# A two-layer graph convolution: counting steps moved between layers, the product put between the halves of the sums, an earlier wait for the first gathers

**Profiler page.** One profiled execution on the slowest core, in us unless ns is written; L12 is line 12 of the kernel. 1 busy time (PEld: TensorE's weight loads), 2 busy tenths in 40 slices (PEclk: granted clock), 3 DMA queues, 4 the chain that ended last, 5 costly groups with the idle time before them and its releaser, 6 DMA issues. The chain is left out here.

```text
span 1122.8 us, 33831 instructions
## 1 busy us (share of the span) xinstructions
PE 826.2 (74%) x13162; PEld 760.5 (68%) x13162; DVE 976.8 (87%) x2390; ACT 742.4 (66%) x2763; POOL 810.8 (72%) x813
## 2 busy tenths in 40 slices
PE   0688578887888887777773767678788777776765
PEld 0587356787788876776672767677677766666765
DVE  8889888999999997877773569999899999999997
ACT  2312245988998997777771457776677677867674
POOL 8277775777777777777755777777777777777771
PEclk9999867898998989888886679998898989999997
DMA  9997211322322322222233244445444443444434
GB/s 207 198 289 282 56 28 42 83 70 66 82 67 66 82 68 69 68 67 57 68 68 92 52 83 89 88 95 116 94 85 88 95 95 76 95 95 97 85 75 66
DMA packets 148692, 105.09 MB, mean 94 GB/s; under 512 B 115768, under 2 KB 128760, under 8 KB 147836
## 3 DMA queue, kind: packets, MB, share of 16 engines
q1 hardware_dynamic: 123176, 71.17, 23.9%
q0 software_dynamic: 25216, 32.50, 17.2%
q10 hardware_dynamic: 212, 0.42, 0.1%
HBM read 58.92 MB, written 45.11 MB: 93 GB/s over the span
## 5 line engine op out<-in xcount | busy, mean ns | idle before, releaser
L849 POOL DMA_INDIRECT c_rows<-table,k_row_i x394 | 380.0, 964 | 136.0 <-issue 118.9
L849 POOL DMA_INDIRECT k_rows<-table,k_row_i x346 | 348.6, 1008 | 114.2 <-issue 103.9
L908 PEld LDWEIGHTS c_out<-k_wcat,c_uvt 128*128 128x128 f32 x1516 | 209.4, 219 | 85.9 <-ACT c_uvt L990 54.1
L908 PE MATMUL c_out<-k_wcat,c_uvt 128*128 128x64 f32 x1516 | 215.1, 303 | 71.1 <-ACT c_uvt L990 68.9
L981 ACT ACTIVATE c_sum<-c_sum,k_xh 128x64 f32<-128x64 f32 x762 | 163.8, 307 | 143.5 <-DVE c_sum L1200 143.5
L1141 DVE TENSOR_SCALAR c_sel<-k_place,k_grid 128x512 bf16<-128x512 f16 (+1 forms) x788 | 244.6, 379 | 0.0
L882 PE MATMUL c_sum<-c_rows,c_sel 128*128 128x64 bf16 x4701 | 169.0, 202 | 42.9 <-DVE c_rows L1151 41.3
L882 PEld LDWEIGHTS c_sum<-c_rows,c_sel 128*128 128x128 bf16 x4701 | 165.5, 104 | 47.0 <-issue 45.6
L968 ACT ACTIVATE c_own<-k_xh 128x64 f32<-128x64 f32 x762 | 195.2, 387 | 0.0
L882 PE MATMUL c_sum<-c_yr,c_sel 128*128 128x64 bf16 x1567 | 177.6, 206 | 1.6 <-DVE c_lo L1171 1.5
L882 PE MATMUL c_sum<-c_rest,c_sel 128*128 128x64 bf16 x1567 | 176.6, 207 | 0.0
(11 more groups left out here) (210 smaller groups left out, 1222.6 us busy)
## 6 DMA issues: line engine op xcount, KB each, us to landing
table<-c_y SPq DMA_DIRECT2D x47, 384.0 KB
out<-c_y SPq DMA_DIRECT2D x47, 256.0 KB, 2.6
c_res<-in_x SPq DMA_DIRECT2D x46, 256.0 KB
table<-k_xh SPq DMA_DIRECT2D x4, 1820.0 KB
c_rows<-table,k_row_i POOLq DMA_INDIRECT x394
k_rows<-table,k_row_i POOLq DMA_INDIRECT x346
table<-k_xh SPq DMA_DIRECT2D x1, 3575.0 KB
table<-k_xh SPq DMA_DIRECT2D x1, 1040.0 KB
```

Of the source, the lines that this page charges most:

```text
L849: nc.gpsimd.indirect_dma_start(out=rows[:, b % RING, i], out_offset=None, in_=tables[l], in_offset=bass.IndirectOffsetOnAxis(ap=k.row_i[:, ...
L908: last = nc.tensor.matmul(out_bank(g)[:, n, :], uvt[:, g % 2, n, :], weights, start=True, stop=True)
```

**Timings so far.**

- time, median of 3 runs: 1125.55 us (1123.38 to 1126.1)
- the profiled execution's own time: 1124.4 us
- its span in the profile: 1122.8 us
- busy: VectorE (DVE): 976.8 us, 87%
- busy: TensorE matmul (PE): 826.2 us, 74%
- busy: GpSimd (POOL): 810.8 us, 72%
- busy: ScalarE (ACT): 742.4 us, 66%
- mean granted TensorE clock: 0.885
- first and last gather of layer one: 119.7 and 581.2 us
- first and last gather of layer two: 598.4 and 1097.1 us

**Computes.**

```python
def _ngcf_conv(x, W1, W2, src, dst, n_nodes):
    ones = jnp.ones(src.shape[0], dtype=x.dtype)
    deg_out = jnp.clip(jax.ops.segment_sum(ones, src, num_segments=n_nodes), 1.0)
    deg_in = jnp.clip(jax.ops.segment_sum(ones, dst, num_segments=n_nodes), 1.0)
    norm = jax.lax.rsqrt(deg_out[src] * deg_in[dst])
    h_src = x[src]
    h_dst = x[dst]
    msg = (h_src @ W1 + h_src * h_dst @ W2) * norm[:, None]
    agg = jax.ops.segment_sum(msg, dst, num_segments=n_nodes)
    return x @ W1 + agg

h = _ngcf_conv(x, W1_1, W2_1, src, dst, n)
h = jax.nn.relu(h)
h = _ngcf_conv(h, W1_2, W2_2, src, dst, n)
x = _layernorm(x + h, axis=-1)
```

**Patch.** Three edits. The steps of a round of six in which a unit is counted are exchanged between the layers: five in layer one and two in layer two. TensorE sums the first four chunks of a batch, then multiplies the group of two steps before, then sums the other four. In layer two the gathers of batches 2 to 7 wait for one half batch more of finished sums than the ring needs (batch 2, which had no wait, for two counts more).

```diff
+SOONER = ({}, {2: 2, 3: 1, 4: 1, 5: 1, 6: 1, 7: 1})
-COUNT_STEPS = [(0, 3), (0, 1, 2, 3, 4)]
+COUNT_STEPS = [(0, 1, 2, 3, 4), (0, 3)]
...
                     if i % HALF_BATCH == 0:
-                        done(pool, summed, sums_of(b - RING) - 1 + i // HALF_BATCH)
+                        done(pool, summed, 2 * (b - RING) + 1 + i // HALF_BATCH + SOONER[l].get(b, 0))
...
-            def add_up(b, turn=None):
-                until(sel_made, b + 1, turn, STEPS_A_ROUND)
-                until(split, b + 1, turn, STEPS_A_ROUND)
-                for i in range(BATCH[b]):
+            def add_up(b, turn=None, from_chunk=0, to_chunk=8):
+                if from_chunk == 0:
+                    until(sel_made, b + 1, turn, STEPS_A_ROUND)
+                    until(split, b + 1, turn, STEPS_A_ROUND)
+                for i in range(from_chunk, min(BATCH[b], to_chunk)):
...
+                add_up(s, turn, 0, HALF_BATCH)
                 for g in ended(s - 2):
                     multiply(g, turn)
-                add_up(s, turn)
+                add_up(s, turn, HALF_BATCH, BATCH[s])
                 for g in ended(s - 1):
                     turn_over(g, turn)
```

**Predicted.** The prediction took VectorE to pace layer one until about 400 us and GpSimd's gathers to pace layer two. It summed 1125.5 + 27 (layer one) - 6 (layer two) to about 1146 us, range 1130 to 1158 us.

**After the run.** New time over old: 1.0081, so slower.

The kernel after takes 1136.0 us (median of 11 runs, 1128.02 to 1140.57), the kernel before 1125.55 us (median of 11); the ratio is 1.0081, 95% interval 1.0057 to 1.0105. It is slower by about 10 us. The profiled execution of after took 1137.01 us, its span is 1135.4 us, 12.6 us more than before.

What follows compares the result with a forecast made beforehand.

Steps and rivals of the forecast that it cites:

- a part that the forecast had put at nothing: Both layers: the product between the halves of the sums was forecast to cost nothing.
- helps TensorE, which does not pace: Product between the halves of the sums: it helps only TensorE, which does not set the pace, so 0 us.
- 38.2 us of waits for rows: Layer one: VectorE's wait for gathered rows, the slack the moved counting can fill; about 30 us of it filled.
- let VectorE pace that layer until about 400 us: Layer one: VectorE paces until about 400 us (94.36 us busy of 100), then waits for gathers.
- 27 us in layer one: Layer one ends about 27 us later, from 21 units of counting moved into it.
- 6 back in layer two: Layer two gives back 4 to 8 us, entered as 6: gathers a little shorter, VectorE less late in the tail.
- The price of a unit: Layer one: each counting unit costs VectorE 2.74 us, so the 21 moved units cost 57.5 us.
- 30 us of the 57.5: Layer one: of 57.5 us of moved counting, about 30 fill VectorE's waits for rows; waits near the layer's end stay.
- the strongest against itself: Counting fills all waits and small gaps: layer one +5 us, layer two -8, tail -3, near 1119 us; faster given 0.10.
- right at nothing: Layer two's first gathers: stricter waits cost nothing, since the sums they ask for are done before GpSimd comes to them.

**Why the prediction was wrong.**

The forecast was 1146 us, slower by some 20 us, all from the counting. The kernel is slower by about 10 us (1136.0 against 1125.55, ratio 1.0081 with an interval of 1.0057 to 1.0105), and the counting steps exchanged alone cost nothing that can be told from noise. That the side came out right was luck: the loss comes from a part that the forecast had put at nothing.

**The main cause: the product between the halves of the sums, in the first six steps of layer one.** The prediction put this part at nothing, since it "helps TensorE, which does not pace". That step failed. With only this in the kernel before, and only in steps 0 to 5 of layer one, the time was 1133.12 us, 7.2 us slower (ratio 1.0059, 1.0036 to 1.0081); with the whole change but the product in its old place in those steps it was 1129.82 us, 6.2 us faster than the whole. The mechanism is an order across three engines. In those steps the sums of four chunks, with lookups between them that wait for VectorE, now stand ahead of the product, so it comes some 5.7 us later (173.15 against 167.46 us in the trace of the whole change). ScalarE's relu of it stands ahead of a square root that VectorE needs, and VectorE waits 13.6 us for that root in all, where it waited 0.3. The wait comes with the product's place in the first six steps and goes with it; that it is this wait, and nothing else that the later product delays, which carries the loss on to GpSimd is read from the traces, since no run moved the root ahead of the relu. That an engine does not pace says nothing of what its program order makes others wait for.

**Why the later slack did not buy it back.** VectorE had 38.2 us of waits for rows later in layer one, and the prediction let VectorE pace that layer until about 400 us. But GpSimd paces it from 200 us on, in the kernel before too. Its gaps before gathers from 200 to 580 us there (us in total, times, longest):

```profile
POOL k_rows L849 <- issue: 87.8, 288, 0.3
POOL k_rows L849 <- PE c_sum L882: 0.6, 2, 0.3
```

It issues gather after gather and waits for nothing above an ordinary 0.3 us. Only at the start does it wait for its ring of eight batches, for sums that VectorE's delay holds up. With the product moved in the first six steps alone those waits were 18.1 us instead of 11.2 over the execution, and the layer's last gather started 5.8 us later. What an engine without slack loses at the start stays lost; slack of another engine later is of no use to it.

**The counting: forecast 27 us in layer one, 6 back in layer two; measured 1126.41 against 1125.94 us, ratio 1.0008 (0.9989 to 1.0027), with the counting steps exchanged alone.** The price of a unit was right (forecast 2.74 us; after, 65.1 and 21.6 us for 32 units, 2.71 each), and what layer two gives back too: in that run's trace its gathers span 493.5 us instead of 498.7, and what follows 24.8 instead of 25.7. The wrong term is layer one: layer two's first gather came 8.6 us later, not 27. The prediction let 30 us of the 57.5 be filled into waits and charged the rest to the end, as if VectorE paced it. In fact VectorE's idle time from 200 to 580 us fell from 52.6 to 7.8 us, so 44.8 us were filled, and the layer's end is set by GpSimd, which lost only 7.5 us to longer gathers. Layer one thus went nearly the way that the prediction had named as the strongest against itself (all waits and small gaps filled, 5 us more in layer one, 11 back), but only 6 us came back. With seven units fewer in layer one the whole change still took 1135.16 us; had VectorE paced, 10 to 16 us should have gone. In the trace of the whole change longer gathers make up 9.8 of the 14.1 us by which layer one's last gather starts later, but beside the product, too, the counting did not show in the time: 1136.0 us for the whole, 1136.61 us with the product alone.

**The rest, and what stays open.** The product moved everywhere, without the counting, took 1136.61 us, so beside the 7.2 us of the first six steps some 3 us belong to its place in the later steps. In layer two alone it cost 1.2 us, not to be told from nothing (ratio 0.9994 to 1.0032). In layer one's loop the trace with the product alone shows one place: at step 47 VectorE waits 4.06 us for sums whose second half stands behind the product, where before the product ran while rows were still being cut. That wait hung on TensorE's granted clock as well: at 0.50 the product took 3.66 us there, and in the whole change, at 1.00, it took 1.98 us and the wait was 0.17 us. So step 47 does not explain the rest of the whole change's loss, and where that lies stays open. The stricter waits in layer two end no wait above 0.3 us in the trace; they were right at nothing, as far as the trace tells, but no run had them alone.

**What to carry to other kernels.**

Before moving an instruction on an engine that does not pace, follow its result through the program orders of the engines behind it, in every phase: the first steps can have an order of their own that the loop does not show. To price added work, first name the engine that sets the stage's end, then ask what the work does to that engine; idle time of an engine that does not set it can swallow more than its listed waits (44.8 us here, where 38.2 were listed). And a delay at a stage's start reaches the end if the engine that paces the stage has no slack later.

**What the runs showed of the hardware.**

In these traces a gather on GpSimd takes longer where a VectorE instruction with two SBUF inputs began just before it. In the kernel after (timeline, both engines):

```profile
310.03 0.68 DVE L1188 TENSOR_TENSOR c_hot_l<-k_lanes,c_lane 128x1024 f16<-128x1024 f16 x1
310.09 1.43 POOL L850 DMA_INDIRECT k_rows<-table,k_row_i  x1 [0.30 <-issue]
...
313.94 0.69 DVE L1174 TENSOR_TENSOR c_lo<-c_rest 128x512 bf16<-128x512 f32 x1
314.33 1.12 POOL L850 DMA_INDIRECT k_rows<-table,k_row_i  x1 [0.31 <-issue]
```

and in layer two of the kernel before:

```profile
745.02 0.94 POOL L849 DMA_INDIRECT c_rows<-table,k_row_i  x1 [0.30 <-issue]
745.29 0.68 DVE L1185 TENSOR_TENSOR c_hot_l<-k_lanes,c_lane 128x1024 f16<-128x1024 f16 x1
```

Where c_hot_l, a one-hot matrix of a counting unit, begins 0.06 us ahead of the gather, the gather takes 1.43 us; begun 0.27 us behind it, the gather takes its usual 0.94 us. Beside c_lo, begun 0.39 us ahead, it takes 1.12 us. From 210 to 400 us of the kernel after all 18 instructions that make c_hot_l began 0.06 to 0.20 us ahead of a gather, which took 1.29 to 1.44 us; from 700 to 900 us of the kernel before all 17 of them overlapped a gather from 0.00 to 0.54 us behind its start, and these took 0.94 to 0.96 us. With the counting steps exchanged alone, the gathers of layer one that took 0.99 us or more and began while c_hot_l ran were 34, together 15.9 us longer than at 0.944 us apiece; before, they were 8, together 3.0 us longer. For the other gathers of that length this excess was 5.4 us smaller than before, which leaves the 7.5 us by which the counting lengthened layer one's gathers. In layer two the shortening lies mostly on gathers that began while c_hot_t ran: 23 with an excess of 4.4 us before, 6 with 1.1 us with the counting exchanged. These are sums over the timelines' rows, and no run changed the order of the two engines alone.

The Trainium skill, "SBUF — State Buffer", section "Who interferes with whom", states that a VectorE instruction with two SBUF inputs contends with a GpSimd instruction that reads SBUF, and that the order of issue decides which of the two is held up; the rows above agree, 1.43 us where c_hot_l began first against 0.94 us where the gather did.
